# Last stage of a graph network layer: slot ranks as rectified row sums on ScalarE, bias and half of the own scaling on GpSimd

**Profiler page.** One profiled execution on the slowest core, in us unless ns is written; L12 is line 12 of the kernel. 1 busy time (PEld: TensorE's weight loads), 2 busy tenths in 40 slices (PEclk: granted clock), 3 DMA queues, 4 the chain that ended last, 5 costly groups with the idle time before them and its releaser, 6 DMA issues. The chain is left out here.

```text
span 3559.2 us, 83144 instructions
## 1 busy us (share of the span) xinstructions
PE 3142.0 (88%) x20242; PEld 2496.0 (70%) x20242; DVE 2936.2 (82%) x8550; ACT 2647.4 (74%) x7851; POOL 1946.5 (55%) x1669
## 2 busy tenths in 40 slices
PE   1699999699998289999999999948999999999998
PEld 0355554477776178888888888837888888888887
DVE  8788888678885378888888888848999999999997
ACT  0688888589997467777777777716888888888886
POOL 0344444155554387777777777715555555555552
PEclk6799999899999699999999999978999999999999
DMA  1455555588887478888888888736666666666663
GB/s 33 144 202 203 203 201 193 183 302 305 309 307 253 159 271 310 310 309 309 308 308 309 309 310 309 277 141 223 239 240 225 233 232 238 228 233 235 233 232 116
DMA packets 335702, 861.81 MB, mean 242 GB/s; under 512 B 98483, under 2 KB 152922, under 8 KB 323018
## 3 DMA queue, kind: packets, MB, share of 16 engines
q1 hardware_dynamic: 241082, 678.75, 53.5%
q0 software_dynamic: 66256, 78.94, 7.8%
q10 hardware_dynamic: 28224, 102.77, 7.1%
HBM read 521.95 MB, written 416.52 MB: 264 GB/s over the span
## 5 line engine op out<-in xcount | busy, mean ns | idle before, releaser
L2194 ACT ACTIVATE e_mine<-e_mine,e_attention 128x32 f32<-128x32 f32 x3136 | 685.0, 308 | 123.6 <-DVE e_attention L2329 123.5
L1715 PE MATMUL c_qkv_ps<-w_qkv_lo,c_ht_hi 128*128 128x256 f16 x2352 | 641.8, 273 | 0.0
L1715 PE MATMUL c_qkv_ps<-w_qkv_hi,c_ht_hi 128*128 128x256 f16 x2352 | 641.8, 273 | 0.0
L1715 PE MATMUL c_qkv_ps<-w_qkv_hi,c_ht_lo 128*128 128x256 f16 x2352 | 641.7, 273 | 0.0
L2149 POOL DMA_INDIRECT e_kv<-kv_table,e_near x392 | 396.3, 1011 | 127.9 <-issue 97.5
L1607 POOL DMA_INDIRECT c_got<-y_table,c_near x392 | 395.3, 1008 | 109.9 <-issue 93.1
L2141 POOL TENSOR_TENSOR e_kv<-e_kv,e_part_of 128x1024 f32<-128x1024 f32 x98 | 188.6, 1924 | 439.6 <-DVE e_part_of L2362 439.6
L2209 PE MATMUL e_out_ps<-w_out,e_mean_t 128*128 128x256 f32 x1568 | 395.5, 382 | 0.0
L846 PE MATMUL a_h_ps<-a_ht,w_t 128*128 128x512 f32 x784 | 361.4, 604 | 25.1 <-ACT h L794 21.5
L776 POOL DMA_INDIRECT dst_slots<-dst_word,dst_goal x240 | 236.8, 986 | 268.4 <-ACT a_hn L812 190.8
L1109 PE MATMUL mix_ps<-w_mix,hb 128*128 128x256 f32 x1568 | 356.7, 381 | 21.1 <-ACT hb L1078 21.1
(11 more groups left out here) (426 smaller groups left out, 7829.2 us busy)
## 6 DMA issues: line engine op xcount, KB each, us to landing
kv_table<-c_kv SPq DMA_DIRECT2D x98, 1024.0 KB, 6.7
h_table<-h ACTq DMA_DIRECT2D x98, 512.0 KB, 2.6
h<-h_table SPq DMA_DIRECT2D x98, 512.0 KB
y_table<-y_out ACTq DMA_DIRECT2D x98, 512.0 KB
agg_table<-agg_out SPq DMA_DIRECT2D x98, 512.0 KB, 3.3
c_agg<-agg_table SPq DMA_DIRECT2D x98, 512.0 KB, 4.5
x_table<-c_x SPq DMA_DIRECT2D x98, 512.0 KB, 2.7
q_table<-c_q SPq DMA_DIRECT2D x98, 512.0 KB, 4.3
```

Source lines behind the costliest of these rows:

```text
L1715: last = nc.tensor.matmul(qkv_ps[n][:, j * D:(j + 1) * D], h[u][:, kc, j * P:(j + 1) * P], wt[:, kc, n * D:(n + 1) * D], start=m == 0, sto ...
L2194: last = nc.scalar.activation(of_head, of_head, ACT.Copy, scale=attention[u][:, j, h, 0:1])
```

**Old kernel.**

| what | value |
|---|---|
| median of 3 runs | 3562.23 us |
| profiled execution, own time / span | 3561.16 us / 3559.2 us |
| PE (TensorE) busy | 3142.0 us, 88% |
| DVE (VectorE) busy | 2936.2 us, 82% |
| ACT (ScalarE) busy | 2647.4 us, 74% |
| POOL (GpSimd) busy | 1946.5 us, 55% |
| chain that ended last | DVE 24%, issue 6%, PE 2% of the span |

**Computes.**

```python
s = jnp.einsum('edh,edh->eh', q[row], k[col])
m = jax.ops.segment_max(s, row, num_segments=n)
e = jnp.exp(s - m[row])
z = jax.ops.segment_sum(e, row, num_segments=n)
a = e / z[row]
out = jax.ops.segment_sum(a[:, None, :] * v[col], row, num_segments=n)
return out.reshape(n, -1) @ Wo + bo          # and x = x + this
```

**Change tried.** The rank of an edge comes from a product with a matrix that has 128 added on its diagonal; ScalarE subtracts 128, cuts off below zero and sums each row. The own rows are added in the same accumulation as the gathered ones, by a product with the identity instead of a transpose, and `mean_ps` has two buffers. The bias is added to the residual rows on GpSimd in fp32, and GpSimd scales two of the four own rows of each tile. In the stage before, one evacuation moves from the start of an iteration to the end of the one ahead.

```diff
@@ stage before, vector @@
 def step(at):
-    if at(8) is not None:
-        evacuate(at(8), 2)
...
     if at(7) is not None:
         evacuate(at(7), 1)
+        evacuate(at(7), 2)
@@ last stage @@
-mean_ps = part.enter_context(nc.psum_tensor("e_mean_ps", [P, TILE], F32))
-own_ps = part.enter_context(nc.psum_tensor("e_own_ps", [P, TILE], F32))
+mean_ps = [part.enter_context(nc.psum_tensor(f"e_mean_ps{kc}", [P, TILE], F32)) for kc in range(KC)]
@@ gpsimd, step @@
 if at(3) is not None:
...
+    hold(pool, x1_loaded[w], n * 16 + 16)
+    nc.gpsimd.tensor_tensor(x1[w][:, :, :], x1[w][:, :, :], b_out[:, :].unsqueeze(1).to_broadcast([P, ROWS, D]),
+                            ALU.add).then_inc(biased, 1)
     hold(pool, part_ready, t + 1)
     value = kv[w][:, :, D:2 * D].rearrange("p r (h d) -> p r h d", h=H)
     nc.gpsimd.tensor_tensor(value, value, part_of[s][:, :, :].unsqueeze(3).to_broadcast([P, ROWS, H, DH]),
                             ALU.mult).then_inc(shared, 1)
+if at(2) is not None:
+    t, (w, n), u = ring_tile(at(2)), in_ring(at(2), RING), at(2)[1] % 2
+    hold(pool, mine_loaded[w], n * 16 + 16)
+    hold(pool, attention_ready, t + 1)
+    of_last = mine[w][:, 2:ROWS, :].rearrange("p r (h d) -> p r h d", h=H)
+    nc.gpsimd.tensor_tensor(of_last, of_last, attention[u][:, 2:ROWS, :, 0:1].to_broadcast([P, 2, H, DH]),
+                            ALU.mult).then_inc(own_last, 1)
 if at(-2) is not None:
...
@@ scalar, step @@
+if at(0) is not None:
+    t, u = ring_tile(at(0)), at(0)[1] % 2
+    act.wait_ge(prefix_ready, t + 1)
+    wait_past(act, layer_ready, t - 1)
+    for j in range(ROWS):
+        last = nc.scalar.activation(counted[u][:, j, :], prefix_ps[:, j, :], ACT.Relu, bias=minus_p[:, 0:1],
+                                    accum_out=rank[u][:, j:j + 1])
+    last.then_inc(ranked, 1)
...
-        for j in range(kc * 2, kc * 2 + 2):
+        for j in (kc,):
             for h in range(H):
                 of_head = mine[w][:, j, h * DH:(h + 1) * DH]
                 last = nc.scalar.activation(of_head, of_head, ACT.Copy, scale=attention[u][:, j, h, 0:1])
@@ tensor, product @@
-        nc.tensor.matmul(out_ps[:, j, :], all_b[:, :], b_out[:, :], start=True, stop=False)
@@ tensor, mean @@
     pe.wait_ge(shared, t + 1)
     pe.wait_ge(own_shared, t * 2 + 2)
-    wait_past(pe, mean_t_ready, t * 2 + kc)
+    pe.wait_ge(own_last, t + 1)
+    wait_past(pe, mean_t_ready, t * 2 + (kc - 1))
     for j in range(ROWS):
-        nc.tensor.matmul(mean_ps[:, j * P:(j + 1) * P], kv[w][:, j, D + kc * P:D + (kc + 1) * P], hot[w][:, j, :],
-                         start=True, stop=True)
-    for j in range(ROWS):
-        last = nc.tensor.transpose(own_ps[:, j * P:(j + 1) * P], mine[w][:, j, kc * P:(kc + 1) * P], ident[:, :])
+        nc.tensor.matmul(mean_ps[kc][:, j * P:(j + 1) * P], kv[w][:, j, D + kc * P:D + (kc + 1) * P], hot[w][:, j, :],
+                         start=True, stop=False)
+        last = nc.tensor.matmul(mean_ps[kc][:, j * P:(j + 1) * P], mine[w][:, j, kc * P:(kc + 1) * P],
+                                ident[:, :], start=False, stop=True)
     last.then_inc(mean_ready, 1)
@@ tensor, step @@
-            last = nc.tensor.matmul(prefix_ps[:, j, :], before_h[:, :], hot_h[s][:, j, :], start=True, stop=True)
+            last = nc.tensor.matmul(prefix_ps[:, j, :], beyond_h[:, :], hot_h[s][:, j, :], start=True, stop=True)
@@ vector @@
+v.scalar_tensor_tensor(beyond_h[:, :], ident_h[:, :], float(P), before_h[:, :], ALU.mult, ALU.add).then_inc(beyond_ready, 1)
+v.memset(minus_p[:, :], -float(P)).then_inc(beyond_ready, 1)
...
-    v.tensor_tensor(mean_t[u][:, kc, :], own_ps[:, :], mean_t[u][:, kc, :], ALU.add).then_inc(mean_t_ready, 1)
...
+        wait_past(dve, own_last, t - 1)
...
-        for j in range(ROWS):
-            last = v.scalar_tensor_tensor(counted[u][:, j, :], prefix_ps[:, j, :], 1.0, hot_h[s][:, j, :], ALU.mult, ALU.mult,
-                                          accum_out=rank[u][:, j:j + 1])
-        last.then_inc(ranked, 1)
```

More of the change, by code:

```diff
@@ L246, in build @@
         w_out = sb("w_out", [P, KC, D])
-        b_out = sb("b_out", [P, D], BF16)
-        all_b = sb("all_b", [P, P], BF16)
+        b_out = sb("b_out", [P, D])
         eps_col = sb("eps_col", [P, 1])
@@ L374, in build @@
             n_loads = 14 + H
-            b_out_n = sb("b_out_n", [P, D], where=part)
-            b_rest = sb("b_rest", [P, 2, D], where=part)
-            b_thirds = sb("b_thirds", [P, 3, D], BF16, where=part)
             with nc.Block() as block:
@@ L389, in _ @@
                     pairs = [(w1_n[:, :, :], halves(w1)), (w2_n[:, :, :], halves(w2)), (wg_n[:, :, :], halves(w_gcn)),
-                             (b_out_n[:, :], bo.partition_broadcast(P))]
+                             (b_out[:, :], bo.partition_broadcast(P))]
                     rows_of_head = wo.rearrange("(d h) n -> h d n", h=H)
@@ L439, in _ @@
                     pool.memset(far_end[:, :], 0.0).then_inc(chain, 1)
-                    pool.memset(all_b[:, :], 1.0).then_inc(const_ready, 1)
                     pool.memset(ones[:, :], 1.0).then_inc(const_ready, 1)
@@ L465, in _ @@
                     pe.wait_ge(loaded, 16 * n_loads)
-                    pe.wait_ge(const_ready, 19)
+                    pe.wait_ge(const_ready, 18)
                     for b, w in enumerate((w1_n, wg_n)):
@@ L512, in _ @@
                     dve.wait_ge(edges_loaded, 16 * plan.edge_loads)
-                    dve.wait_ge(const_ready, 19)
+                    dve.wait_ge(const_ready, 18)
                     link(v.tensor_copy(edges_f[:, :, :], edges[:, :, :]))
@@ L649, in _ @@
                     v.tensor_scalar(dst_goal[:, :], pair_f[:, 0, :], -float(subtiles), float(1 << 21), ALU.add, ALU.min)
[L651 to L659, removed]
                     dve.wait_ge(w_peaks_ready, 1)
@@ L2036, in build @@
             rank = [sb(f"e_rank{u}", [P, ROWS], where=part) for u in two]
+            beyond_h = sb("e_beyond_h", [P, P], F16, where=part)
+            minus_p = sb("e_minus_p", [P, 1], where=part)
+            beyond_ready = sem("e_beyond_ready")
             layer = [sb(f"e_layer{w}", [P, ROWS, LAYERS], where=part) for w in short]
@@ L2091, in build @@
             own_shared = sem("e_own_shared")
+            own_last = sem("e_own_last")
             shared = sem("e_shared")
@@ L2094, in build @@
             mean_t_ready = sem("e_mean_t_ready")
-            mean_copied = sem("e_mean_copied")
             product_ready = sem("e_product_ready")
             result_ready = sem("e_result_ready")
+            biased = sem("e_biased")
             def flat(tile):
@@ L2155, in _ @@
             def _(act):
+                act.wait_ge(beyond_ready, 2)
                 def step(at):
@@ L2185, in step @@
                             act.wait_ge(mean_ready, t * 2 + (kc + 1))
-                            nc.scalar.activation(mean_t[u][:, kc, :], mean_ps[:, :], ACT.Copy).then_inc(mean_copied, 1)
+                            nc.scalar.activation(mean_t[u][:, kc, :], mean_ps[kc][:, :], ACT.Copy).then_inc(mean_t_ready, 1)
                         if at(2) is not None:
@@ L2200, in _ @@
             def _(pe):
+                pe.wait_ge(beyond_ready, 1)
                 def product(at, half):
@@ L2206, in product @@
                         row = half * 2 + j
-                        nc.tensor.matmul(out_ps[:, j, :], all_b[:, :], b_out[:, :], start=True, stop=False)
                         for kc in range(KC):
                             last = nc.tensor.matmul(out_ps[:, j, :], mean_t[u][:, kc, row * P:(row + 1) * P],
-                                                    w_out[:, kc, :], start=False, stop=kc == KC - 1)
+                                                    w_out[:, kc, :], start=kc == 0, stop=kc == KC - 1)
                     last.then_inc(product_ready, 1)
@@ L2276, in _ @@
                 v = nc.vector
+                v.scalar_tensor_tensor(beyond_h[:, :], ident_h[:, :], float(P), before_h[:, :], ALU.mult, ALU.add).then_inc(beyond_ready, 1)
+                v.memset(minus_p[:, :], -float(P)).then_inc(beyond_ready, 1)
                 for w in long:
                     v.memset(kv[w][:, :, :], 0.0).then_inc(kv_cleared, 1)
-                def add_own(at, kc):
-                    t, u = ring_tile(at), at[1] % 2
-                    dve.wait_ge(mean_copied, t * 2 + (kc + 1))
-                    v.tensor_tensor(mean_t[u][:, kc, :], own_ps[:, :], mean_t[u][:, kc, :], ALU.add).then_inc(mean_t_ready, 1)
                 def result(at, half):
@@ L2287, in result @@
                     dve.wait_ge(product_ready, t * 2 + (half + 1))
-                    dve.wait_ge(x1_loaded[w], n * 16 + 16)
+                    dve.wait_ge(biased, t + 1)
                     here = x1[w][:, half * 2:half * 2 + 2, :]
@@ L2338, in step @@
                         last.then_inc(hot_h_ready, 1)
-                    if at(3) is not None:
-                        add_own(at(3), 0)
```

(7 more changed lines are left out.)

**Effect.** Change in run time: +9.1%.

The kernel takes 3885.52 us (median of 8 runs, 3882.92 to 3897.1) against 3561.99 us: a ratio of 1.0914, 95% interval 1.09 to 1.0928. The change costs 324 us, all in the last stage: its first subtraction of the maximum starts at 2419.2 us instead of 2424.0, and the span ends at 3878.2 us instead of 3559.2.

A forecast was written before the change was run, and what follows sets the result against it. A last-stage loop was to bound it: GpSimd 9.9, weighted sum onward 9.15, VectorE 5.10, handoffs 0.7: 24.9 us per two tiles, 12.4 each, plus 0.15. Against 11.43, about 1.1 us on 98 tiles, 110 us: 3670 us, range 3590 to 3720.

The forecast's parts named there:

- The direction and the loop: Last stage: slower by over 0.3% (chance 0.80); attention, GpSimd's ordered work and TensorE's weighted sum close a loop, 12.4 us per tile.
- VectorE's stretch of 5.10 us: Last stage, first VectorE pass of an iteration to the end of the attention pass: 5.10 us, taken from the kernel before.
- The second stretch that was carried over: Last stage, first weighted sum on TensorE to the next first VectorE pass: 9.15 us, taken from the kernel before.
- 0.7 us of handoffs: Handoffs in the last stage's loop, put at about 0.7 us within 24.9 us for two tiles.
- GpSimd's prices: GpSimd per tile in the last stage: bias addition 1.92 us, half-size scaling 0.96 us, about 9.9 us busy in all.
- The slack of 0.15 us: Last stage: returns of the unrolled loop and a slower bias pass add some 0.15 us per tile.
- GpSimd alone would fit: Last stage: GpSimd's busy time of about 9.9 us per tile would by itself fit; the period before was 11.43 us.
- The strongest other side: GpSimd's passes quicker or ahead of the wait, TensorE sets about 11.0 us, 3520 us; faster by over 0.3% had chance 0.15.
- ScalarE's loop return: Last stage, returns of the unrolled loop: together with a slower bias pass, some 0.15 us per tile.
- TensorE's real products in place of transposes: Last stage: TensorE stays about level, losing the bias products while the transposes become full fp32 products.

**Why the prediction was wrong in size.**

**Main cause.** The change made the kernel slower because of GpSimd's two new passes, the bias and half of the own scaling. With all own rows scaled on ScalarE and the bias left out, the rest of the change took 3520.47 us, 365 us less than the 3885.52 us of the whole. The two passes cost in two ways. Their order behind the attention closes a loop, which the prediction had. And while they read SBUF, the memory in which the engines' operands lie, they hold VectorE's passes over SBUF, which lie on that loop; this it had not. The subtraction of the maximum, 0.47 us in the mean before, averages 3.28 us over its 98 executions after the change. With the maximum, the total and its inverse in PSUM, the memory of TensorE's results, and GpSimd's work unchanged, the subtraction took 0.45 us, though 94 of the 98 ran beside a GpSimd pass, and the kernel 111 us less time (3774.65 us); that edit also used one bank for both weighted sums. With all own rows on ScalarE, the same move to PSUM brought 3791.72 us down to 3630.17 us, in part because the bias pass then fell on other passes of VectorE. The Trainium skill, "SBUF — State Buffer", section "Who interferes with whom", states that a VectorE instruction with two SBUF inputs contends with a GpSimd instruction that reads SBUF, and that the loser is blocked and not slowed. The traces agree: the subtraction that began under the bias pass took 4.03 us.

**The direction and the loop: right.** The forecast was a loop from the attention through GpSimd's scaling, gathers, bias and product to TensorE's weighted sum and back to the attention two iterations later, at about 12.4 us per tile. It exists: once the softmax's small columns (maximum, total and inverse) lay in PSUM, the iterations without a return of ScalarE's unrolled loop had a median of 12.6 us (one from 3010.79 to 3023.39).

**The step that failed: VectorE's stretch of 5.10 us from the softmax's first pass to the end of the attention was carried over from the rows of before.** In the kernel after it averaged 8.25 us; in one iteration, which took 16.1 us, it was 10.29 us. Of the 3.15 us more, 2.8 are the subtraction's, held by GpSimd's passes. Adding GpSimd's busy time and asking whether it fits into the period left out what a GpSimd pass does to VectorE. The second stretch that was carried over, 9.15 us from TensorE's first weighted sum to the next first pass of VectorE, averaged 10.51 us. With these two means, the 10.5 us that GpSimd's rows after the change add up to, and the forecast's 0.7 us of handoffs, the forecast's own loop gives 30.0 us for two tiles, 15.0 us per tile (an estimate); the measured mean was 14.8 us, where the forecast came to 12.4 us and some 0.15 us more. So the form of the loop was right and its terms too short, VectorE's by most. Since one lap covers two tiles, about half of the hold shows in the time per tile. The trace of before held a sign of it: one of its 98 subtractions ran beside a GpSimd product and took 1.47 us, the others 0.46.

**GpSimd's prices: a little low.** The bias pass took 2.36 us (forecast 1.92) and the scaling of two own rows 1.09 us (forecast 0.96), 0.6 us per lap together, 0.3 us per tile. The slack of 0.15 us, meant for the bias pass and the returns of the unrolled loop, did not cover it. The trace of before had the better price: in an earlier stage a GpSimd addition of the same size took 2358 ns.

**"GpSimd alone would fit": true of its time, but that did not make the passes free.** With no wait for the attention, and only the bias pass and the product on GpSimd, the kernel still took 3791.72 us; the bias pass then held the own weight's product (1.14 us in the mean, 0.22 before) and the bound on the total (1.39 us, 0.26 before).

**The strongest other side: its size was right, for a kernel without the two new GpSimd passes.** The forecast said 3520 us at a period of about 11.0 us if GpSimd's passes ran quicker than priced or ahead of the wait, so that TensorE set the period. That condition did not come about. With the own rows on ScalarE and the bias left out, TensorE did set it, busy 499.32 of 500 us, and the kernel took 3520.47 us at about 10.99 us. So TensorE's real products in place of transposes and the ranks on ScalarE do no harm there, as was forecast. From there the own scaling on GpSimd alone adds 169 us (one run), the bias pass alone 271 us, both together 365 us.

**ScalarE's loop return: sized too small.** The forecast gave the returns of the unrolled loop, with a slower bias pass, 0.15 us per tile. When GpSimd took half of the scaling, ScalarE began to stand idle 7 to 8 us at each return (51.0 us in seven returns over 600 us). Where this delayed the exponential it was on the path, as by 2.6 us in one iteration. Iterations with a return averaged 17.6 us and the others 14.35, some 0.4 us per tile or 43 us in all; with the columns in PSUM it was 19.5 and 12.78, some 88 us (estimates). With all own rows on ScalarE the idle time was 7.4 us over the same 600 us. Why is open; no run isolated it.

**TensorE's clock: not separated.** From 2900 to 3400 us the granted clock was 0.93 in the mean after the change and 0.94 with the columns in PSUM; it was 1.00 before, with the own rows back on ScalarE and the columns in PSUM, and with the own rows back and no bias. A fall came behind a wait: in one iteration with the columns in PSUM TensorE stood idle for 4.5 us ahead of the attention's products, and from 2977 to 2980 us the clock was 0.50, the level of 1.2 GHz. At a mean of 0.93 some 14% of the time is at that level, which costs at most half of it, 1 us per tile, if TensorE was on the path all the while (an estimate). How much of the loss beside the hold this is, no run isolates.

**What to carry to other kernels.**

Before moving elementwise work to GpSimd, list which VectorE passes will run beside it and where their operands lie; a pass on the critical loop with two operands in SBUF, or a short one with a scalar, can be stretched to the end of GpSimd's pass, while a subtraction with one operand in PSUM, or a reduction, was not. An engine's free time does not show this cost, and neither does the idle time of the held engine: look for the same instruction with a longer mean. Where a moved pass also waits for a result of the loop, everything behind it in that engine's order joins the loop.

**What the runs showed of the hardware.**

- The hold can span two GpSimd passes. The subtraction began at 3011.78 under the bias pass (3011.27 to 3013.63) and ended at 3015.81, behind the product that followed it (to 3015.49). Of the 98 subtractions of the kernel after, 84 overlap both passes; they took 3.64 us in the mean.
- Where the hold falls is a matter of phase. GpSimd's passes held the subtraction (3.34 us in the mean), the bound on the total (1.39 us) or the one-hot rows (1.05 us each instead of 0.25), depending on where in VectorE's iteration they ran in that kernel.
- The short operations with a scalar are held too: the fp16 one-hot rows, and the fp32 bound while it lay in SBUF (1.39 us in the mean, 0.18 us where no pass or gather of GpSimd ran beside it). The reductions over 288 elements stayed at 0.45 to 0.46 us in all these runs.
- GpSimd's hold can begin before its row does: the bound that started at 3023.38 lasted to the end of a bias pass whose row starts at 3023.73. This was with all own rows on ScalarE, and all 49 bounds of that kernel that met a bias pass began 0.1 to 0.7 us ahead of its row and ended 0.05 us behind it; four that ran beside gathers alone took 0.18 to 0.36 us.
- ScalarE's return of an unrolled loop could cost 7 to 8 us, with two packets of the instruction queue moving in the 8.4 us of the one looked at, the later one 1.7 us before its end. The Trainium skill, "Runtime: NRT & Kernel Launch", section "Instruction fetch mechanics", states that a taken branch whose target is not in the window held forces a fetch before execution goes on; no run here shows that this is the cause.
